# Hyperbolic attention stage of a four-layer GNN: transposed one-hot matrices from ScalarE instead of TensorE transposes, PSUM sums doubled

## Chip, cores and metric

One core of one Trainium2 chip. The metric is the device time of one execution in microseconds (us), the median of the runs shown. Before: 9775.68 us, median of 3 runs (9775.22 to 9775.8).

## What is computed

12,500 nodes with 64 features, 212,500 edges sorted by destination. Four graph layers follow each other, each on `relu(layernorm(x))` and added to `x`: a softmax aggregation with edge features (layer 0), a mean aggregation (layer 1), a hyperbolic attention (layer 2) and a relational attention with 8 edge types (layer 3). The change is in layer 2, whose edge part is

```
row, col = edge_index                        # src, dst
u, v = -hh[row], hh[col]                     # hyperbolic node vectors
rn = norm of the Moebius sum of u and v      # per edge
e  = -2/sqrt(c) * arctanh(clip(sqrt(c)*rn, 1e-8, 0.98))
attention = softmax of e over the edges of one row
att_log_h = segment_sum(attention * log_h[col], row)
```

The kernel takes the softmax without the maximum: for each edge `exp(e)` is a power of `(1-q)/(1+q)`, and 64 weighted numerators and one denominator are summed per row node and divided later.

## The kernel before

The program is a sequence of stages, one after the other: set-up, the softmax edges of layer 0, its end (which also sorts the edges by their `src` node), the mean edges, their end, the hyperbolic edges (`hyperbolic_edges`, from L1147), their end, the softmax edges of layer 3, its end. The three other edge stages have the same form as this one: GpSimd (POOL) gathers rows of a table by indirect DMAs, 8 per step, and the other engines work on them.

**The hyperbolic stage.** The sorted edges lie in NT = 1840 tiles of 128, each of which belongs to one block of 128 nodes. An edge's record in `lists` is 256 times (other node's row) plus a local place, 1 to 128, within its block (0 for padding). A chunk is BT = 8 tiles; there are CHB = 230 chunks. Buffers have SLOTS = 4 slots. For each chunk:

- SP (`load_blocks`, L1202): reads 8 block numbers into registers (L1205) and issues 8 DMAs (L1208), each the 128 rows of 65 floats of a block, into `near`. It waits until `expand` of the chunk four earlier is done.
- POOL (L1216 to L1225): 8 indirect DMAs (L1223), each 128 rows of 130 floats of the other node, into `rows_d`. It waits until `multiplied` of the chunk four earlier. Its code is written out for all chunks.
- DVE `compare` (L1340): one-hot matrices `hot` (edge x place), two instructions of 128x512.
- PE `turn_hot` (L1248): 8 transposes of `hot` into the PSUM tile `ps_hot`; ACT `move` (L1282) copies them to `hot_t`.
- PE `expand` (L1255): 8 matmuls `hot_t` x `near` into `ps_src`, which gives each edge its own node's vector. An fp32 matmul shows as two MATMUL records.
- DVE `differ` (L1348): product and difference with the gathered rows. ACT `square`, DVE `distances`, ACT `root`, DVE `ratios`, ACT `weigh` (Ln, Exp): the weight of each edge. The three functions of ACT each have an ACT_TABLE_LOAD ahead.
- DVE `messages` (L1378): gathered rows times weight. PE `add_up` (L1238): 8 matmuls `hot` x messages into `ps_sum`, then `multiplied`.
- DVE `runs` (L1383): 8 instructions that carry a running sum from tile to tile (it restarts where the block changes). ACT `store` (L1294) writes `run` to `run_g`.

**The order.** A helper (`steps`, L431) writes each engine's program: in step s it emits the listed stages in the listed order, each for chunk s minus its lag. The orders are:

```
PE : add_up(s-3), expand(s-1), turn_hot(s)
ACT: square(s-2), root(s-2), weigh(s-2), move(s), store(s-3)
DVE: differ(s-2), messages(s-3), compare(s), distances(s-2), ratios(s-2), runs(s-3)
```

`slot_free(eng, sem, c, ago=n)` makes the engine wait until the named work is done for chunk c-n. `add_up` waits with `ago=1` until the running sums of the chunk before are taken (there is one `ps_sum`).

Ahead of the loop, PE turns the records (L1234), DVE splits them into row numbers `idx_d` and places `loc` (L1331 to L1337), and POOL may start its gathers after the first half (`u_step` 3).

Of the kernel before, what the change touches and what calls it, by code (L numbers as in the profile page):

```python
# [18 lines left out]
F32 = mybir.dt.float32  # L19
BF16 = mybir.dt.bfloat16  # L20
# [55 lines left out]
def build(nc, x, src, dst, edge_attr, edge_type, w0a, b0a, gamma, beta, w0b, b0b, scale0,  # L76
          w1, b1, w2, c2, w3, al3, ar3, b3, out):
    with ExitStack() as whole:
# [6 lines left out]
        block_g = dram("block_g", (NT,), I32)  # L85
        goes_g = dram("goes_g", (NT,), F32)
        final_g = dram("final_g", (BLOCKS * P,), I32)
        run_g = dram("run_g", ((NT + 1) * P, ACC2), F32)
# [28 lines left out]
        bins = sb("bins", [P, BLOCKS], BF16)  # L117
        cat = sb("cat", [P, PARTS, BLOCKS + PC], F32)
        record = sb("record", [P, PER], F32)
        c_cols = sb("c_cols", [P, 8], F32)  # L120
# [91 lines left out]
        recs = lists[:, 0:TALL * P].rearrange("p (q n) -> p q n", n=P)  # L212
        minus_low = lists[:, 0:PER]
        base = sb("base", [P, PARTS, BLOCKS], F32, sorting)
        count_b = sb("count_b", [P, 2, HOT], BF16, counts)
# [931 lines left out]
        def hyperbolic_edges(c_col, inv_sqrt_c):  # L1147

            with nc.cleanup_on_exit(), ExitStack() as ctx:
# [6 lines left out]
                def sem(name):  # L1156
# [7 lines left out]
                idx_d = buf("idx_d", [P, NT], I32)  # L1164
                loc = buf("loc", [P, NT])
                near = buf("near", [P, SLOTS, BT, D + 1])
                rows_d = buf("rows_d", [P, SLOTS, BT, ROW2])
# [10 lines left out]
                ps_place = psum("ps_place", [P, W])  # L1178
                ps_hot = psum("ps_hot", [P, 2, W])
                ps_src = psum("ps_src", [P, 2, W])  # L1180
                ps_sum = psum("ps_sum", [P, 2, W])
                got_near, got_rows, put = ([sem(f"{n}{b}") for b in range(SLOTS)] for n in ("got_near", "got_rows", "put"))
                upright, got_map, placed, spread, cleared, split, compared, turned, moved, expanded, apart, squared, spaced, rooted, bounded, \
                    weighed, messaged, multiplied, ran, u_step, c_turn, d_step, r_step, l_step, issue, issue_a, pe_turn = (sem(n) for n in (
                        "upright got_map placed spread cleared split compared turned moved expanded apart squared spaced rooted bounded "
                        "weighed messaged multiplied ran u_step c_turn d_step r_step l_step issue issue_a pe_turn").split())
# [5 lines left out]
                def by_halves(a):  # L1192
                    return a.rearrange("p (t k) f -> p t k f", t=2)

                with nc.Block() as block:
                    @block.sync
                    def _(sp):
                        sp.dma_start(block_s[:, :], block_g.rearrange("(a n) -> a n", a=1)).then_inc(got_map, 16)
                        sp.dma_start(goes_on[:, :], goes_g.rearrange("(a n) -> a n", a=1).broadcast_to([P, NT])).then_inc(got_map, 16)
                        sp.wait_ge(got_map, 32)  # L1200

                        def load_blocks(c, b, r):  # L1202
                            slot_free(sp, expanded, c, ago=SLOTS)
                            sp.sem_inc(issue, 1)
                            _, blocks = nc.values_load_multi_w_load_instructions(  # L1205
                                block_s[0:1, bass.ds(c * BT, BT)], engines=(mybir.EngineType.SP,), min_val=0, max_val=BLOCKS - 1)
                            for k, at in enumerate(blocks):
                                sp.dma_start(near[:, b, k, :], table2[bass.ds(at * P, P), 0:D + 1]).then_inc(got_near[b], 16)  # L1208

                        steps(sp, CHB, (0, load_blocks))  # L1210

                    @block.gpsimd
                    def _(pool):
                        pool.iota(place[:, :], pattern=[[1, P]], base=1, channel_multiplier=0,
                                  allow_small_or_imprecise_dtypes=True).then_inc(placed, 1)

                        for c in range(CHB):
# [10 lines left out]
                    def _(pe):  # L1228
# [8 lines left out]

                        def add_up(c, b, r):  # L1238
                            pe.wait_ge(messaged, c + 1)
                            slot_free(pe, ran, c, each=BT, ago=1)  # L1240
                            pe.sem_inc(pe_turn, 1)
                            for k in range(BT):
                                mm = nc.tensor.matmul(ps_sum[:, k // HB, (k % HB) * ACC2:(k % HB + 1) * ACC2], hot[:, b, k, :],  # L1243
                                                      rows_d[:, b, k, D + 1:ROW2], start=True, stop=True)
# [60 lines left out]
                    def _(dve):  # L1305
# [17 lines left out]
                        for t in range(2):  # L1323
# [13 lines left out]
                            v.tensor_copy(loc[:, at], loc_i[:, 0:n]).then_inc(u_step, 1)  # L1337
                            dve.wait_ge(u_step, 3 * t + 3)

                        def compare(c, b, r):  # L1340
# [42 lines left out]
                        def runs(c, b, r):  # L1383
                            dve.wait_ge(multiplied, c + 1)
                            slot_free(dve, put[b], r, each=16, ago=1)
                            for k in range(BT):
                                slot_free(dve, ran, c * BT + k if isinstance(c, int) else c * BT + k, ago=1)
                                before = run[:, b, k - 1, :] if k else run[:, (b - 1) % SLOTS, BT - 1, :]
                                v.scalar_tensor_tensor(run[:, b, k, :], before, goes_on[:, bass.ds(c * BT + k, 1)],  # L1389
                                                       ps_sum[:, k // HB, (k % HB) * ACC2:(k % HB + 1) * ACC2], ALU.mult, ALU.add) \  # L1390
# [869 lines left out]
```

## Time and profile before

| | |
|---|---|
| median of the runs | 9775.68 us |
| span of the profiled execution | 11897.1 us |
| hyperbolic stage in it, first to last gather | 5934.7 to 8973.3 us |
| busy shares over the span | PE 52%, DVE 60%, ACT 41%, POOL 59% |
| mean granted TensorE clock | 0.636 of 2.4 GHz |

The profiled execution has no time of its own beside its span, and the span is 22% longer than the median of the runs without the profiler. Its engine times (what one instruction takes) and its waits have to be read apart for that reason. DMA issues, register and branch instructions are not counted as busy; MATMUL records have modelled ends.

### The profile page before, as it was taken

The page shows a single profiled execution, that of the slowest core. Times are in us where ns is not written, and L with a number is a line of the kernel's source. Part 1 is how long each engine was busy: PE and PEld are TensorE (multiplying, and loading weights), DVE is VectorE, ACT ScalarE, POOL GpSimd, SP SyncE. Part 2 cuts the span into 40 slices and gives each one's busy share as a digit, 9 for nine tenths or more (in the row PEclk, how much of TensorE's full clock was granted, in tenths as well). Part 3 has the DMA queues.
Part 4 walks back from the last instruction along what each step waited for, and adds up shares of the span by engine and source line. Part 5 has one row for each costly group of instructions (what it writes and reads, how often), then busy time and mean ns, then how long its engine had stood idle before and what let it go on. Part 6 is the DMA issues. An engine that isn't in the chain of part 4 may idle for free. (4 is left out here: it accounts for less than half of the span.)

```text
span 11897.1 us, 122808 instructions
## 1 busy us (share of the span) xinstructions
PE 6205.5 (52%) x28151; PEld 5446.9 (46%) x28151; DVE 7097.6 (60%) x14671; ACT 4900.8 (41%) x10378; POOL 7035.0 (59%) x7381
## 2 busy tenths in 40 slices
PE   3444444434255555551366666666665555555552
PEld 2444444432255555551356666666664344444441
DVE  5666666666455555531655555555555577777775
ACT  4555555532155555550244444444444222222221
POOL 5666666654666666667055555555554666666665
PEclk7667676665577777775555555555556666666665
DMA  5444444443222222222133444444444444444442
GB/s 117 112 111 111 111 110 110 110 89 130 55 56 57 56 56 56 57 55 20 32 78 79 81 81 80 80 82 80 80 81 135 106 116 115 115 116 113 116 114 78
DMA packets 1475564, 1051.26 MB, mean 88 GB/s; under 512 B 1027429, under 2 KB 1192798, under 8 KB 1474097
## 3 DMA queue, kind: packets, MB, share of 16 engines
q0 software_dynamic: 235520, 312.13, 14.7%
q1 hardware_dynamic: 842054, 371.05, 13.2%
q10 hardware_dynamic: 397557, 363.20, 9.4%
q8 instruction: 162, 2.65, 0.1%
q14 instruction: 271, 2.22, 0.1%
HBM read 574.49 MB, written 471.02 MB: 88 GB/s over the span
## 5 line engine op out<-in xcount | busy, mean ns | idle before, releaser
L1223 POOL DMA_INDIRECT h_rows_d<-table,h_idx_d x1840 | 1755.3, 954 | 1292.5 <-PE h_ps_sum L1243 698.0
L616 POOL DMA_INDIRECT rows<-table,idx_all x1664 | 1569.9, 943 | 974.7 <-issue 460.9
L1006 POOL DMA_INDIRECT m_rows<-table,idx_all x1664 | 1570.8, 944 | 877.4 <-issue 454.6
L616 POOL DMA_INDIRECT rows<-table3s,idx_all x1664 | 1570.0, 943 | 855.0 <-issue 475.8
L1036 PE MATMUL m_ps_sort<-m_hot_high,m_hot_low 128*128 128x224 f32 x3328 | 1050.4, 495 | 950.4 <-issue 793.0
L1036 PEld LDWEIGHTS m_ps_sort<-m_hot_high,m_hot_low 128*128 128x128 f32 x3328 | 916.0, 281 | 1056.0 <-issue 911.3
L1243 PE MATMUL h_ps_sum<-h_rows_d,h_hot 128*128 128x65 f32 x3680 | 831.3, 417 | 605.1 <-DVE h_rows_d L1380 354.6
L1243 PEld LDWEIGHTS h_ps_sum<-h_rows_d,h_hot 128*128 128x128 f32 x3680 | 794.8, 328 | 689.6 <-issue 689.6
L863 ACT ACTIVATE ex<-ex 128x512 f32<-128x512 f32 x416 | 261.9, 630 | 2010.3 <-issue 1060.6
L1261 PE MATMUL h_ps_src<-h_near,h_hot_t 128*128 128x65 f32 x3680 | 837.8, 419 | 405.9 <-DMA h_near<-table 218.0
L1261 PEld LDWEIGHTS h_ps_src<-h_near,h_hot_t 128*128 128x128 f32 x3680 | 804.1, 331 | 433.4 <-issue 432.5
L1099 DVE TENSOR_TENSOR_SCAN m_sums<-m_same_b,m_sums,m_ps_rows 128x512 f32<-128x512 bf16 x208 | 266.2, 1280 | 1049.7 <-issue 888.2
L808 PE MATMUL ps_score<-ident,wide 128*128 128x128 f32 x1664 | 431.8, 441 | 842.7 <-issue 490.5
L808 PEld LDWEIGHTS ps_score<-ident,wide 128*128 128x128 f32 x1664 | 370.5, 328 | 1041.7 <-issue 628.8
L1285 ACT ACTIVATE h_hot_t<-h_ps_hot 128x1024 f32<-128x1024 f32 x230 | 235.3, 1023 | 1483.3 <-DMA at_first<-m_zeros 1364.7
L778 PE MATMUL ps_count<-hot_high,hot_low 128*128 128x98 bf16 x1664 | 163.4, 268 | 1281.1 <-issue 948.1
L820 PE MATMUL ps_out<-ident,sums 128*128 128x128 f32 x3328 | 750.3, 400 | 48.5 <-DVE sums L694 27.9
L778 PEld LDWEIGHTS ps_count<-hot_high,hot_low 128*128 128x128 bf16 x1664 | 120.7, 129 | 1376.1 <-issue 1014.1
L820 PEld LDWEIGHTS ps_out<-ident,sums 128*128 128x128 f32 x3328 | 642.1, 224 | 92.3 <-issue 62.3
L1074 ACT ACTIVATE m_hot_low<-m_hot_low,record,m_slope 128x128 f32<-128x128 f32 x1664 | 660.0, 480 | 6.1
L1389 DVE SCALAR_TENSOR_TENSOR h_run<-h_run,h_goes_on,h_ps_sum 128x65 f32<-128x65 f32 x1840 | 519.0, 282 | 232.8 <-PE h_ps_sum L1243 5.4
L1138 DVE SCALAR_TENSOR_TENSOR m_junk<-cat,m_ps_base 128x98 f32<-128x98 f32 (+61 forms) x1664 | 593.7, 420 | 88.1 <-issue 48.7
(441 smaller groups left out, 15639.0 us busy)
## 6 DMA issues: line engine op xcount, KB each, us to landing
scan<-out_e ACTq DMA_DIRECT2D x832, 256.0 KB
h_near<-table SPq DMA_DIRECT2D x1840, 32.5 KB
run_g<-h_run ACTq DMA_DIRECT2D x230, 260.0 KB
part_b<-part SPq DMA_DIRECT2D x832, 64.0 KB
max_b<-top ACTq DMA_DIRECT2D x416, 128.0 KB
scan<-m_out_e SPq DMA_DIRECT2D x416, 128.0 KB
attr<-in_edge_attr SPq DMA_DIRECT2D x415, 128.0 KB
h_rows_d<-table,h_idx_d POOLq DMA_INDIRECT x1840
```

The lines of the kernel that those rows point to most:

```text
L616: pool.indirect_dma_start(out=rows[:, b, k, h * GW:(h + 1) * GW], out_offset=None, in_=table3s.rearrange("n (q f) -> (n q) f", f=HEADS) if ...
L778: mm = nc.tensor.matmul(ps_hist, hot_low[:, b % 2, g, :], hot_high[:, b % 2, g, :], start=False, stop=c == STEPS - 1 and g == PARTS - 1)
L808: nc.tensor.matmul(ps_score[:, c % SCORES, k::TILES], wide[:, b % 2, k, :], ident[:, :], start=False, stop=k == TILES - 1)
L820: mm = nc.tensor.transpose(ps_out[:, j, k * P:(k + 1) * P], sums[:, b % 2, j, k::TILES], ident[:, :])
L1006: pool.indirect_dma_start(out=rows[:, b, k, h * D:(h + 1) * D], out_offset=None, in_=table1, in_offset=bass.IndirectOffsetOnAxis(ap=idx_al ...
L1036: nc.tensor.matmul(ps_sort[:, 0:SORTED], hot_low[:, w % 2, j, :], hot_high[:, w % 2, j, :], start=n == 0, stop=n == PC - 1).then_inc(place ...
L1074: ins = a.activation(hot_low[:, w % 2, j, :], hot_low[:, w % 2, j, :], ACT.Relu, bias=record[:, at:at + 1], scale=slope[:, at:at + 1])
L1138: v.scalar_tensor_tensor(junk[:, at % 4, 0:BLOCKS + n], cat[:, p, 0:BLOCKS + n], cat[:, p, BLOCKS + n:BLOCKS + n + 1], ps_base[:, 0:BLOCKS ...
L1223: pool.indirect_dma_start(out=rows_d[:, b, k, :], out_offset=None, in_=table2, in_offset=bass.IndirectOffsetOnAxis(ap=idx_d[:, c * BT + k: ...
L1243: mm = nc.tensor.matmul(ps_sum[:, k // HB, (k % HB) * ACC2:(k % HB + 1) * ACC2], hot[:, b, k, :], rows_d[:, b, k, D + 1:ROW2], start=True, ...
L1261: mm = nc.tensor.matmul(ps_src[:, k // HB, (k % HB) * (D + 1):(k % HB + 1) * (D + 1)], hot_t[:, b % 2, k * P:(k + 1) * P], near[:, b, k, : ...
L1389: v.scalar_tensor_tensor(run[:, b, k, :], before, goes_on[:, bass.ds(c * BT + k, 1)], ps_sum[:, k // HB, (k % HB) * ACC2:(k % HB + 1) * AC ...
```

## The change

`hot_t` is no longer the transposed `hot`. The places of all edges are written once to DRAM as bf16 (`loc_g`, edge after edge); for each chunk SP loads its 1024 places to all 128 partitions (one DMA with a source of one 2 KB row, 256 KB in all), and ACT builds the transposed one-hot itself: Square(place of the edge - place of the partition), then Relu(1 - that). The 8 transposes, `ps_hot` in the loop, and the copy out of it are gone. Ahead of the loop DVE makes the bf16 places in the layout of `lists` (three instructions of 1792 columns and three of 128), before the first `compare`, and SP waits for them, writes them with two DMAs and waits for these.

The PSUM banks that come free make `ps_sums` double, chunk by chunk; `add_up` waits for the running sums of two chunks before (`ago=2`, the default), and now also for `compare`; `runs` and `store` go from lag 3 to lag 4. The tiles `cat` and `record` are moved to a scope that ends before the stage, so that its buffers fit.

The new orders:

```
PE : add_up(s-3), expand(s-1)
ACT: square(s-2), root(s-2), weigh(s-2), spread_hot(s), store(s-4)
DVE: differ(s-2), messages(s-3), compare(s), distances(s-2), ratios(s-2), runs(s-4)
SP : load_loc(s), load_blocks(s)
```

```diff
+        loc_g = dram("loc_g", (NT * P,), BF16)
...
+                loc_b = buf("loc_b", [P, SLOTS, BT * P], BF16)
+                tall_loc = loc_b[:, 0:2, :].rearrange("p s n -> p (s n)")[:, 0:TALL * P].rearrange("p (q n) -> p q n", n=P)
+                tall_i = buf("tall_i", [P, TALL * P], I32)
+                minus_place = buf("minus_place", [P, 1])
...
-                ps_hot = psum("ps_hot", [P, 2, W])
                 ps_src = psum("ps_src", [P, 2, W])
-                ps_sum = psum("ps_sum", [P, 2, W])
+                ps_sums = psum("ps_sums", [P, 4, W])
+                ps_hot = ps_sums[:, 0:2, :]
...
+                def sum_of(b, k):
+                    return ps_sums[:, 2 * (b % 2) + k // HB, (k % HB) * ACC2:(k % HB + 1) * ACC2]
...
                         sp.wait_ge(got_map, 32)
+                        whole_q, rest_q = NT // P, NT % P
+                        sp.wait_ge(t_step, 6)
+                        sp.dma_start(loc_g[0:whole_q * P * P].rearrange("(q t n) -> t q n", t=P, n=P), tall_loc[:, 0:whole_q, :]).then_inc(kept_loc, 16)
+                        sp.dma_start(loc_g[whole_q * P * P:NT * P].rearrange("(t n) -> t n", n=P), tall_loc[0:rest_q, whole_q, :]).then_inc(kept_loc, 16)
+                        sp.wait_ge(kept_loc, 32)
+
+                        def load_loc(c, b, r):
+                            slot_free(sp, moved, c, ago=SLOTS)
+                            sp.dma_start(loc_b[:, b, :], loc_g[bass.ds(c * (BT * P), BT * P)].rearrange("(a n) -> a n", a=1)
+                                         .broadcast_to([P, BT * P])).then_inc(got_loc[b], 16)
...
-                        steps(sp, CHB, (0, load_blocks))
+                        steps(sp, CHB, (0, load_loc), (0, load_blocks))
...
                         def add_up(c, b, r):
+                            pe.wait_ge(compared, c + 1)
                             pe.wait_ge(messaged, c + 1)
-                            slot_free(pe, ran, c, each=BT, ago=1)
+                            slot_free(pe, ran, c, each=BT)
...
-                        def turn_hot(c, b, r):
-                            pe.wait_ge(compared, c + 1)
-                            slot_free(pe, moved, c, ago=1)
-                            pe.sem_inc(pe_turn, 1)
-                            for k in range(BT):
-                                mm = nc.tensor.transpose(ps_hot[:, k // HB, (k % HB) * P:(k % HB + 1) * P], hot[:, b, k, :], ident[:, :])
-                            mm.then_inc(turned, 1)
...
-                        steps(pe, CHB, (3, add_up), (1, expand), (0, turn_hot))
+                        steps(pe, CHB, (3, add_up), (1, expand))
...
-                        def move(c, b, r):
-                            act.wait_ge(turned, c + 1)
+                        def spread_hot(c, b, r):
+                            act.wait_ge(got_loc[b], r * 16 + 16)
                             slot_free(act, expanded, c)
-                            a.activation(hot_t[:, b % 2, :].rearrange("p (t n) -> p t n", t=2), ps_hot[:, :, :], ACT.Copy).then_inc(moved, 1)
+                            a.activation(hot_t[:, b % 2, :], loc_b[:, b, :], ACT.Square, bias=minus_place[:, :]).then_inc(blurred, 1)
+                            act.wait_ge(blurred, c + 1)
+                            a.activation(hot_t[:, b % 2, :], hot_t[:, b % 2, :], ACT.Relu, scale=-1.0, bias=1.0).then_inc(moved, 1)
...
-                        steps(act, CHB, (2, square), (2, root), (2, weigh), (0, move), (3, store))
+                        act.wait_ge(numbered, 1)
+                        steps(act, CHB, (2, square), (2, root), (2, weigh), (0, spread_hot), (4, store))
...
+                        for m, (parts, cols) in enumerate(((slice(0, P), slice(0, whole)), (slice(0, rest), slice(whole, whole + P)))):
+                            v.tensor_copy(tall_i[parts, cols], lists[parts, cols]).then_inc(t_step, 1)
...
-                        steps(dve, CHB, (2, differ), (3, messages), (0, compare), (2, distances), (2, ratios), (3, runs))
+                        steps(dve, CHB, (2, differ), (3, messages), (0, compare), (2, distances), (2, ratios), (4, runs))
```

## Rows read from the trace of the kernel before

**Rows 1.** Head of the page.
```profile
span 11897.1 us, 122808 instructions
```

**Rows 2.** Page, part 5: the gathers (count, busy, mean ns; idle before, releaser).
```profile
L1223 POOL DMA_INDIRECT h_rows_d<-table,h_idx_d x1840 | 1755.3, 954 | 1292.5 <-PE h_ps_sum L1243 698.0
L616 POOL DMA_INDIRECT rows<-table,idx_all x1664 | 1569.9, 943 | 974.7 <-issue 460.9
L1006 POOL DMA_INDIRECT m_rows<-table,idx_all x1664 | 1570.8, 944 | 877.4 <-issue 454.6
L616 POOL DMA_INDIRECT rows<-table3s,idx_all x1664 | 1570.0, 943 | 855.0 <-issue 475.8
```

**Rows 3.** Busy by stretch: PE, PEld, DVE, ACT, POOL, PEclk, DMA share, GB/s.
```profile
6000.00:7000.00 1000.00, 673.66 (x3017) 636.74 (x3016) 547.52 (x1740) 462.08 (x604) 577.85 (x606) 0.50 0.41 81
```

**Rows 4.** Groups by line, 6000 to 8950 us (223 chunks).
```profile
L1252 PE MATMUL h_ps_hot<-ident,h_hot 128*128 128x128 f32 x1784 | 426.0, 417 | 0.0
...
L1280 ACT ACT_TABLE_LOAD x222 | 284.8, 1283 | 3.9
L1285 ACT ACTIVATE h_hot_t<-h_ps_hot 128x1024 f32<-128x1024 f32 x222 | 227.1, 1023 | 1415.3 <-DMA at_first<-m_zeros 1312.1 <-PE h_ps_hot L1252 60.5 <-issue 42.7
...
L1361 DVE TENSOR_REDUCE h_dist<-h_diff 128x8 f32<-128x512 f32 x222 | 151.9, 684 | 645.3 <-ACT h_diff L1276 579.2 <-issue 66.1
```

**Rows 5.** Timeline of one period: start, us, engine, line, idle before.
```profile
7401.91 0.69 DVE L1361 TENSOR_REDUCE h_dist<-h_diff 128x8 f32<-128x512 f32 x1 [4.61 <-issue]
...
7404.91 3.20 DVE L1389 SCALAR_TENSOR_TENSOR h_run<-h_run,h_goes_on,h_ps_sum 128x65 f32<-128x65 f32 x8
7404.99 1.91 PE L1252 MATMUL h_ps_hot<-ident,h_hot 128*128 128x128 f32 x8
...
7408.08 0.17 DVE L1352 TENSOR_TENSOR h_prod<-h_ps_src,h_rows_d 128x8 f32<-128x8 f32 x1
...
7408.76 0.69 DVE L1380 TENSOR_TENSOR h_rows_d<-h_rows_d,h_weight 128x520 f32<-128x520 f32 x1
...
7409.37 1.28 DVE L1344 TENSOR_TENSOR h_hot<-h_ps_place,h_loc 128x512 f32<-128x512 f32 x2
...
7409.69 3.65 PE L1243 MATMUL h_ps_sum<-h_rows_d,h_hot 128*128 128x65 f32 x16 [2.79 <-DVE h_rows_d L1380]
...
7411.49 1.02 ACT L1285 ACTIVATE h_hot_t<-h_ps_hot 128x1024 f32<-128x1024 f32 x1 [4.55 <-DMA at_first<-m_zeros]
...
7412.41 0.62 ACT L1276 ACTIVATE h_diff<-h_diff 128x512 f32<-128x512 f32 x1
...
7413.14 3.62 PE L1261 MATMUL h_ps_src<-h_near,h_hot_t 128*128 128x65 f32 x16
...
7414.81 0.94 POOL L1223 DMA_INDIRECT h_rows_d<-table,h_idx_d  x1 [2.04 <-PE h_ps_sum L1243]
...
7417.86 0.30 ACT L1292 ACTIVATE h_weight<-h_ratio,c_cols 128x8 f32<-128x8 f32 x1
```

**Rows 6.** Instructions of line L1208 (SP): min/median/max ns.
```profile
L1208 SPq FUSED_REGOPS  x1840: 2/46/1395, 5933.8 to 8980.0; - x184
...
L1208 SPq DMA_DIRECT2D h_near<-table x1840: 2/332/1394, 5933.9 to 8980.1; - x184
```

**Rows 7.** Timeline of SP from 7399 us.
```profile
7402.82 37.31 SPq L1208 DMA_DIRECT2D h_near<-table  x23
```

**Rows 8.** Timeline of the stage's start.
```profile
5935.97 1.08 POOL L1223 DMA_INDIRECT h_rows_d<-table,h_idx_d  x1 [0.30 <-issue]
...
5936.75 0.71 DVE L1337 CAST h_loc<-h_loc_i 128x816 f32<-128x816 int32 x1
...
5942.09 3.65 PE L1261 MATMUL h_ps_src<-h_near,h_hot_t 128*128 128x65 f32 x16 [1.16 <-issue]
...
5973.54 0.94 POOL L1223 DMA_INDIRECT h_rows_d<-table,h_idx_d  x1 [0.30 <-issue]
```

**Rows 9.** Groups by line, mean stage (3200 to 5300 us).
```profile
L1074 ACT ACTIVATE m_hot_low<-m_hot_low,record,m_slope 128x128 f32<-128x128 f32 x1618 | 641.8, 480 | 6.0
```

More of the change, by code:

```diff
@@ L117, in build @@
         bins = sb("bins", [P, BLOCKS], BF16)
-        cat = sb("cat", [P, PARTS, BLOCKS + PC], F32)
-        record = sb("record", [P, PER], F32)
         c_cols = sb("c_cols", [P, 8], F32)
@@ L213, in build @@
         minus_low = lists[:, 0:PER]
+        record = sb("record", [P, PER], F32, sorting)
+        cat = sb("cat", [P, PARTS, BLOCKS + PC], F32, sorting)
         base = sb("base", [P, PARTS, BLOCKS], F32, sorting)
@@ L1178, in hyperbolic_edges @@
                 ps_place = psum("ps_place", [P, W])
-                ps_hot = psum("ps_hot", [P, 2, W])
                 ps_src = psum("ps_src", [P, 2, W])
-                ps_sum = psum("ps_sum", [P, 2, W])
-                got_near, got_rows, put = ([sem(f"{n}{b}") for b in range(SLOTS)] for n in ("got_near", "got_rows", "put"))
-                upright, got_map, placed, spread, cleared, split, compared, turned, moved, expanded, apart, squared, spaced, rooted, bounded, \
+                ps_sums = psum("ps_sums", [P, 4, W])
+                ps_hot = ps_sums[:, 0:2, :]
+                got_loc, got_near, got_rows, put = ([sem(f"{n}{b}") for b in range(SLOTS)] for n in ("got_loc", "got_near", "got_rows", "put"))
+                t_step, kept_loc, numbered, blurred, upright, got_map, placed, spread, cleared, split, compared, moved, expanded, apart, squared, spaced, rooted, bounded, \
                     weighed, messaged, multiplied, ran, u_step, c_turn, d_step, r_step, l_step, issue, issue_a, pe_turn = (sem(n) for n in (
-                        "upright got_map placed spread cleared split compared turned moved expanded apart squared spaced rooted bounded "
+                        "t_step kept_loc numbered blurred upright got_map placed spread cleared split compared moved expanded apart squared spaced rooted bounded "
                         "weighed messaged multiplied ran u_step c_turn d_step r_step l_step issue issue_a pe_turn").split())
@@ L1215, in _ @@
                                   allow_small_or_imprecise_dtypes=True).then_inc(placed, 1)
+                        pool.iota(minus_place[:, :], pattern=[[1, 1]], base=-1, channel_multiplier=-1,
+                                  allow_small_or_imprecise_dtypes=True).then_inc(numbered, 1)
                         for c in range(CHB):
@@ L1238, in add_up @@
                         def add_up(c, b, r):
+                            pe.wait_ge(compared, c + 1)
                             pe.wait_ge(messaged, c + 1)
-                            slot_free(pe, ran, c, each=BT, ago=1)
+                            slot_free(pe, ran, c, each=BT)
                             pe.sem_inc(pe_turn, 1)
                             for k in range(BT):
-                                mm = nc.tensor.matmul(ps_sum[:, k // HB, (k % HB) * ACC2:(k % HB + 1) * ACC2], hot[:, b, k, :],
+                                mm = nc.tensor.matmul(sum_of(b, k), hot[:, b, k, :],
                                                       rows_d[:, b, k, D + 1:ROW2], start=True, stop=True)
                             mm.then_inc(multiplied, 1)
-                        def turn_hot(c, b, r):
-                            pe.wait_ge(compared, c + 1)
-                            slot_free(pe, moved, c, ago=1)
-                            pe.sem_inc(pe_turn, 1)
-                            for k in range(BT):
-                                mm = nc.tensor.transpose(ps_hot[:, k // HB, (k % HB) * P:(k % HB + 1) * P], hot[:, b, k, :], ident[:, :])
-                            mm.then_inc(turned, 1)
                         def expand(c, b, r):
@@ L1338, in _ @@
                             dve.wait_ge(u_step, 3 * t + 3)
+                        whole, rest = NT // P * P, NT % P
+                        tall = tall_loc[:, :, :].rearrange("p q n -> p (q n)")
+                        for m, (parts, cols) in enumerate(((slice(0, P), slice(0, whole)), (slice(0, rest), slice(whole, whole + P)))):
+                            v.tensor_copy(tall_i[parts, cols], lists[parts, cols]).then_inc(t_step, 1)
+                            dve.wait_ge(t_step, 3 * m + 1)
+                            v.tensor_scalar(tall_i[parts, cols], tall_i[parts, cols], 255, None, ALU.bitwise_and).then_inc(t_step, 1)
+                            dve.wait_ge(t_step, 3 * m + 2)
+                            v.tensor_copy(tall[parts, cols], tall_i[parts, cols]).then_inc(t_step, 1)
                         def compare(c, b, r):
@@ L1389, in runs @@
                                 v.scalar_tensor_tensor(run[:, b, k, :], before, goes_on[:, bass.ds(c * BT + k, 1)],
-                                                       ps_sum[:, k // HB, (k % HB) * ACC2:(k % HB + 1) * ACC2], ALU.mult, ALU.add) \
+                                                       sum_of(b, k), ALU.mult, ALU.add) \
                                     .then_inc(ran, 1)
-                        steps(dve, CHB, (2, differ), (3, messages), (0, compare), (2, distances), (2, ratios), (3, runs))
+                        steps(dve, CHB, (2, differ), (3, messages), (0, compare), (2, distances), (2, ratios), (4, runs))
         def scatter_runs(pool, sem):
```

## The prediction

> **What bounds the kernel now.** I read the head of the page first: the span is 11897.1 us [rows 1], the median of the runs 9775.68 us, so the profiled execution holds 2121 us that the runs do not. Which of its times are the profiler's decides this case.
>
> Next the gathers [rows 2]. Busy and idle before them add up to 3047.8 us here (13.25 us for each of 230 chunks), 2544.6, 2448.2 and 2425.0 us in the other three edge stages: 10465.6 us for 6832 gathers, and 1431.5 us for all the rest. While POOL waits for nothing, its gathers follow each other evenly: from the 2nd at 5935.97 to the 32nd at 5973.54 are 30 intervals, 1.252 us each [rows 8], so 10.0 us per chunk. At that pace the four stages take 6832 x 1.252 = 8554 us, and waits are 10465.6 - 8554 = 1912 us. The measured 9775.68 leaves 1222 us for the rest, less than the 1431.5 us it has in the trace. I conclude that the runs without the profiler have next to none of POOL's waits: POOL paces all four stages, this one at 10.0 us per chunk (230 x 10.0 = 2304 us against 3048 traced).
>
> Then the stage itself. In 1000 us PE is busy 674, DVE 548, ACT 462, POOL 578, the clock is at its lower level (0.50, 1.2 GHz), the DMA engines are busy 0.41 [rows 3]. Nobody is full, so I look for the loop that closes slowest. ACT's copy has 1415 us of idle time ahead of it and DVE's reduction 645 us, put down to ACT [rows 4]. The timeline [rows 5] shows why: the transposes start at 7404.99 and last 1.91 us by their (modelled) records, yet the copy starts at 7411.49; POOL resumes only at 7414.81, after `add_up`. SP's 23 loads take 37.31 us, 1.62 us each [rows 7], though a median issue is 332 ns behind 46 ns of register work [rows 6]: 8 x 1.62 = 13.0 us, the whole traced period. PE's completions and SP's queue are late in a way that DVE's, ACT's and POOL's own times (0.94 us per gather early and late) are not. By the sum above most of that is absent from the runs.
>
> **Without those waits**, from [rows 5]: DVE needs 8.74 us from the start of L1361 at 7401.91 to the end of L1344 (7409.37 + 1.28), with no wait in it; one period of its work. PE before: 1.91 + 3.65 + 3.65 = 9.2 us. ACT: 5.75 us from L1276 (7412.41) to the end of L1292 (7418.16), plus the copy, 6.8 us. Because the copy also holds back `square`, DVE and PE share a loop of about 9.25 us. All are below POOL's 10.0.
>
> **The change, part by part.**
>
> Removed: 8 transposes per chunk, 1.91 us of PE. What covered them was POOL's 0.8 us of slack over PE's 9.2; PE's loop becomes `differ` and `messages` on DVE (7408.08 to 7409.45, 1.4 us), 0.2 us of handoff and 7.3 us of matmuls, 8.9 us. The next bound below POOL is then DVE's 8.74.
>
> ACT: the copy of 1.02 us goes; Square with a per-partition bias and Relu come. No row has 1024 columns with such a bias. Below: the copy's 1.02. Above: 128 columns with two per-partition operands take 0.48 us [rows 9], where 0.62 and 1.02 for 512 and 1024 columns give 0.32 for 128; so 0.16 more, 1.18. I take 1.1, Relu 1.02, handoff 0.1: 2.2 us, ACT's loop 8.0 us, under 10.0. `Relu` behind `Square` and a copy has no table load in the mean stage (L1074 is that Relu, [rows 9]); were there one, 1.28 us [rows 4], 9.3 us, still under.
>
> Double sums and `runs` a chunk later: `add_up` no longer waits for the running sums, DVE no longer for `add_up`. 0 in the sum, since POOL covers both; 0.4 us per chunk if POOL did not.
>
> SP: one more DMA per chunk, with a wait on `moved` of four chunks before, which is long past; queued behind it are the 8 block loads, and PE's `expand` waits for those. An unhindered issue is 0.33 us plus register work, about 0.5 us, beside POOL's 10.0: 0. With the traced pace 1.62 us (the slower rival). The 256 KB it moves add to some 80 GB/s [rows 3] about 25 GB/s at 10 us per chunk, on engines 0.41 busy: bounds 0 and, if the gathers' landing were delayed by more than the chunk of lead they have, some 0.1 us per chunk; I take 0.
>
> Start: POOL starts where it did (its `u_step` 3 comes before the new work). DVE's three instructions over 1792 columns cost at most 0.71 x 1792/816 = 1.56 us each [rows 8], with the small ones 5.2 us. SP then writes and reads back, two round trips of at most 4 us each (the first eight block loads, from 5933.9 at 0.5 us each [rows 6], were issued by 5938 and used at 5942.09 [rows 8]). `expand` of chunk 0 moves from 5942 to 5956 at the latest. From its start to the end of `add_up` 0 are 3.65 + 0.8 + 5.75 + 1.4 + 3.65 = 15.3 us, about 5972, and POOL needs it at 5974.8. Bounds 0 and 10 us; I take 2.
>
> Here a rule speaks against the change. The row shows that gathers beside DVE's integer work take 1.08 us and not 0.94 [rows 8], so 0.14 us for each overlapping one, 0.4 us once. The Trainium skill (SBUF — State Buffer, SBUF: two separate sides) says that a DVE copy between SBUF tiles locks the GpSimd cores out of the descriptor writing for its whole length. By it the new copies would cost POOL up to 4.7 us once, and the sum would be 9782 us; the trace shows a far weaker effect.
>
> End: `runs` of the last chunk comes a step later, but `add_up` of it is what it waits for in both: 0.
>
> Sum: 230 x (10.0 - 10.0) + 2 = +2 us on 9775.68: **9778 us**. Against the profiled execution itself the steady term is open, since its period is set by the waits above.
>
> **Rivals.**
>
> *Some of POOL's waits are real (faster).* The 1.252 us per gather may itself be shorter without the profiler; then the measured total leaves room for waits on `add_up`, 3.2 us per chunk in the trace. For it: POOL waits in this stage in nearly every chunk (698.0 us put down to `add_up` [rows 2]), and the rest of the trace need only shrink by 15% for the other reading, which is just possible. Price: from 0.35 us per chunk (the 9.25 loop to 8.9) to 1 us, 80 to 230 us; middle 150, 9625 us. If all 744 us of waits went (3048 - 2304), 9032, but the total speaks against that. The Trainium skill (Runtime: NRT & Kernel Launch, The ~15µs preamble/postamble breakdown) has a fixed gap of 6.2 us between profile and execution; by it the traced waits would all be real. The trace disagrees, 2121 us.
>
> *SP becomes the bound (slower).* SP's loads fill the traced period. If SP is slowed in the runs too, so that it and not POOL sets 10 us, the ninth DMA at the head of each chunk's queue adds at least its issue, 0.5 us, 115 us in all: 9890 us; at the traced 1.62 us it would be 373. It decides from the point where eight loads and the block numbers take over 9.5 us; unhindered the loads take about 4 us (8 x 0.5). Against it: the same total that leaves POOL no waits.
>
> *It doesn't take the work away.* The transposed one-hot needs no data from PE, so the transposes do go; but that PE was late because of them is only the record's order. Then nothing changes: it is the forecast's number.
>
> **Chances.** Forecast (POOL paces before and after) 0.48 with its own range 9760 to 9795; faster rival 0.35; SP 0.12; other slowdowns (ACT's loop, the transfers, a start of 10 us or more) 0.05, about 9810. About 0.2%, 20 us, is what a measurement tells from no change. So faster 0.35, same 0.48, slower 0.17. The range reaches down to 9580, which takes in the faster rival but for its far third, and up to 9810, which leaves out SP's case: 0.48 + 0.25 + 0.05, about 8 in 10.
>
> **What would show it.** Right: in the changed kernel's trace the three other edge stages are as before, gathers still 1.25 us apart within a chunk, and the run time within 20 us though PE has 8 MATMUL records fewer of 40 per chunk here. ACT's two instructions at 1.1 and 1.02 us with no table load; `runs` with no wait. In a trace whose SP loads still take 1.62 us the traced period may even grow to 9 x 1.62 = 14.6 us; that would speak for SP only if the run time grew too. Wrong: a measured gain of 80 us or more means that the runs had waits of POOL that I took for the profiler's.

## The result and the profile after

| | median of the runs (us) | lowest to highest | runs |
|---|---|---|---|
| before | 9775.45 | 9771.44 to 9775.8 | 8 |
| after | 9800.56 | 9798.32 to 9805.55 | 8 |

The ratio is 1.0028, 95% interval [1.0018, 1.0037]: the changed kernel is 25 us slower. The forecast was 9778 us. The experiments ran on three other chips, and each is compared with the kernel before on its own chip: 9788.78 us on the first of them, 9790.7 on the second, 9787.39 on the third. The changed kernel ran again on the second: 9811.68 us, 1.0022 [1.0013, 1.0031].

The page of the changed kernel: its head, and the gathers of the four edge stages (count, busy, mean ns; idle before, releaser), which answer to [rows 1, 2]:

```profile
span 9803.8 us, 120156 instructions
...
L1243 POOL DMA_INDIRECT h_rows_d<-table,h_idx_d x1840 | 1779.7, 967 | 568.5 <-issue 560.6
L617 POOL DMA_INDIRECT rows<-table,idx_all x1664 | 1570.4, 944 | 572.1 <-issue 506.9
L617 POOL DMA_INDIRECT rows<-table3s,idx_all x1664 | 1570.4, 944 | 518.9 <-issue 506.9
L1007 POOL DMA_INDIRECT m_rows<-table,idx_all x1664 | 1571.7, 945 | 507.1 <-issue 507.1
```

This profiled execution took 9805.55 us, next to its span of 9803.8, so its waits are those of the runs. Nothing holds POOL: 560.6 us of "issue" are the 0.305 us after each of 1839 gathers. But a gather of this stage takes 967 ns in the mean, against 944 in the other three.

To compare, I needed a trace of the kernel before that isn't 22% too long, so the unchanged kernel ran again:

> The kernel before, unchanged, for a trace whose span is near its run time. If POOL paced the stage before (the prediction's ground), its 1840 gathers take 2298 to 2345 us from first to last, 8 of them 10.0 to 10.2 us. If the extra 25 us lie in this stage, the changed kernel's 2340.3 us stand against some 2315 here, with gathers of about 0.95 us mean instead of 0.967; if both stages are equal, the loss is at the seams of the stage or in other stages. The rival that waits for add_up are real expects over 2350 us here, with idle times of POOL named after add_up.

It took 9787.89 us. The same lines of its page:

```profile
span 9786.2 us, 122808 instructions
...
L1223 POOL DMA_INDIRECT h_rows_d<-table,h_idx_d x1840 | 1761.9, 958 | 569.0 <-issue 560.6
L616 POOL DMA_INDIRECT rows<-table,idx_all x1664 | 1570.3, 944 | 573.0 <-issue 506.6
L616 POOL DMA_INDIRECT rows<-table3s,idx_all x1664 | 1570.3, 944 | 518.3 <-issue 506.8
L1006 POOL DMA_INDIRECT m_rows<-table,idx_all x1664 | 1571.5, 944 | 507.2 <-issue 507.2
```

The idle time of [rows 2], 1292.5 us, is 569.0 here, and the 698.0 us put down to `add_up` are gone. The difference of the traces is in the first line alone: 1779.7 - 1761.9 = 17.8 us of busy time, and the spans differ by 17.6. So the loss is not a wait. The gathers themselves got longer. (The two traces come from two chips. Outside this stage they agree within 0.2 us, 7463.5 and 7463.7. But on the chip of the result the kernel before was 13 us faster than on this one, and there is no trace of it there that isn't 22% too long: where the other 7 of the 25 us lie stays open.)

Which ones? Taking the k-th gather of each chunk together, all have a mean of 0.94 or 0.95 us in both kernels but the third: 1.055 us before, 1.125 after. 230 x 0.07 = 16 us, and the start adds most of the rest (below). One chunk of each shows it. The timeline of the changed kernel (start, us, engine, line):

```profile
5660.88 0.94 POOL L1243 DMA_INDIRECT h_rows_d<-table,h_idx_d  x1 [0.30 <-issue]
5661.30 0.17 DVE L1377 TENSOR_TENSOR h_prod<-h_ps_src,h_rows_d 128x8 f32<-128x8 f32 x1 [1.57 <-DMA h_rows_d<-table,h_idx_d]
...
5661.98 0.69 DVE L1405 TENSOR_TENSOR h_rows_d<-h_rows_d,h_weight 128x520 f32<-128x520 f32 x1
5662.13 1.36 POOL L1243 DMA_INDIRECT h_rows_d<-table,h_idx_d  x1 [0.30 <-issue]
```

And of the kernel before:

```profile
6006.63 0.94 POOL L1223 DMA_INDIRECT h_rows_d<-table,h_idx_d  x1 [0.30 <-issue]
6006.71 0.17 DVE L1352 TENSOR_TENSOR h_prod<-h_ps_src,h_rows_d 128x8 f32<-128x8 f32 x1 [1.22 <-DMA h_rows_d<-table,h_idx_d]
...
6007.39 0.69 DVE L1380 TENSOR_TENSOR h_rows_d<-h_rows_d,h_weight 128x520 f32<-128x520 f32 x1
6007.88 1.02 POOL L1223 DMA_INDIRECT h_rows_d<-table,h_idx_d  x1 [0.30 <-issue]
```

`differ` starts when the last gather of a chunk has landed (the releaser in the bracket; the landing is read from the start of `differ` throughout); `messages`, with both inputs in SBUF (`rows_d`, `weight`), follows it 0.68 us later, and is still at work when POOL starts the third gather of the next chunk. The later it started, the longer that gather: beside `messages` for 0.20 us it took 1.02, for 0.54 us 1.36. Over all chunks in which `messages` starts within the second gather, by the start of `messages` after the start of the second gather (mean length above 0.944 us of the third, number of chunks in brackets; the last column is from an experiment below):

| start of `messages` | before | after | with a 64-column delay |
|---|---|---|---|
| 0.6 to 0.7 us | 0.00 (10) | 0.01 (8) | |
| 0.7 to 0.8 | 0.08 (106) | 0.07 (67) | 0.09 (4) |
| 0.8 to 0.9 | 0.15 (107) | 0.16 (60) | 0.18 (68) |
| 0.9 to 1.0 | 0.24 (5) | 0.26 (43) | 0.26 (145) |
| 1.0 to 1.1 | | 0.35 (21) | 0.34 (11) |
| 1.1 to 1.25 | | 0.40 (20) | |

One curve for all kernels; the change moved chunks along it. The median start went from 0.80 to 0.85 us, the 95th percentile from 0.88 to 1.15. That is the landing: from the end of the eighth gather to `differ` are 1.67 us before and 1.72 after in the median, 1.75 and 2.03 at the 95th percentile (chunks 11 to 220, without the start and the end of the stage).

Work on DVE as such doesn't do it. The kernel before, 1.3 us later:

```profile
6009.19 0.68 DVE L1361 TENSOR_REDUCE h_dist<-h_diff 128x8 f32<-128x512 f32 x1
6009.20 0.94 POOL L1223 DMA_INDIRECT h_rows_d<-table,h_idx_d  x1 [0.30 <-issue]
```

The reduction, with one input in SBUF, lies across the start of this gather as long as `messages` takes, here and in 223 of the 224 chunks from the sixth to the last but one, for 0.67 us in the mean, and the gather stays at 0.94 us.

What the change was made for did happen. Busy time in a stretch of 1000 us (PE, PEld, DVE, ACT, POOL, PEclk, DMA share, GB/s), changed kernel:

```profile
5200.00:6200.00 1000.00, 694.57 (x3149) 678.77 (x3148) 711.53 (x2264) 717.96 (x887) 759.83 (x788) 0.50 0.59 131
```

and the kernel before, run again:

```profile
5200.00:6200.00 1000.00, 859.04 (x3960) 822.34 (x3960) 717.13 (x2279) 608.23 (x793) 758.39 (x793) 0.51 0.56 106
```

PE is relieved of 165 us in 1000 at the same clock level, and what it gained it waits: the waits from 5100 to 7200 us, changed kernel (waiter, releaser, total us, times, longest),

```profile
PE h_ps_sums L1264 <- DVE h_rows_d L1405: 642.6, 206, 3.5
POOL h_rows_d L1243 <- issue: 503.3, 1651, 0.3
...
DVE h_prod L1377 <- DMA h_rows_d<-table,h_idx_d: 273.5, 207, 1.7
```

and before:

```profile
ACT h_hot_t L1285 <- PE h_ps_hot L1252: 589.6, 208, 2.9
POOL h_rows_d L1223 <- issue: 507.6, 1665, 0.3
...
PE h_ps_sum L1243 <- DVE h_rows_d L1380: 293.1, 208, 3.3
DVE h_prod L1352 <- DMA h_rows_d<-table,h_idx_d: 266.9, 208, 1.5
```

### The profile page after: what moved, and what is told of

It reads as the page before. It is cut to its first block and busy times, and to the rows that moved or that the text cites. A ratio compares the mean times of both kernels' runs of the same rounds, so it can differ in the third digit from the quotient of the medians.

```text
span 9803.8 us, 120156 instructions
## 1 busy us (share of the span) xinstructions
PE 5677.6 (58%) x26311; PEld 5020.2 (51%) x26311; DVE 7091.5 (72%) x14677; ACT 5183.5 (53%) x10608; POOL 7122.1 (73%) x7382
## 5 line engine op out<-in xcount | busy, mean ns | idle before, releaser
L1243 POOL DMA_INDIRECT h_rows_d<-table,h_idx_d x1840 | 1779.7, 967 | 568.5 <-issue 560.6
L1037 PE MATMUL m_ps_sort<-m_hot_high,m_hot_low 128*128 128x224 f32 x3328 | 929.7, 451 | 620.9 <-DVE m_hot_high L1131 537.7
L1264 PE MATMUL h_ps_sums<-h_rows_d,h_hot 128*128 128x65 f32 x3680 | 838.7, 419 | 705.7 <-DVE h_rows_d L1405 695.3
L1264 PEld LDWEIGHTS h_ps_sums<-h_rows_d,h_hot 128*128 128x128 f32 x3680 | 802.1, 330 | 742.3 <-issue 742.3
L1037 PEld LDWEIGHTS m_ps_sort<-m_hot_high,m_hot_low 128*128 128x128 f32 x3328 | 817.2, 251 | 704.6 <-DVE m_hot_high L1131 570.6
L789 PE MATMUL ps_score<-ident,rows 128*128 128x128 f32 x1664 | 534.2, 423 | 819.0 <-DMA rows<-table,idx_all 668.3
L789 PEld LDWEIGHTS ps_score<-ident,rows 128*128 128x128 f32 x1664 | 428.2, 315 | 855.2 <-issue 855.1
L1414 DVE SCALAR_TENSOR_TENSOR h_run<-h_run,h_goes_on,h_ps_sums 128x65 f32<-128x65 f32 x1840 | 518.6, 282 | 240.7 <-issue 12.5
L821 PE MATMUL ps_out<-ident,sums 128*128 128x128 f32 x3328 | 635.5, 353 | 19.7 <-DVE sums L695 19.7
L821 PEld LDWEIGHTS ps_out<-ident,sums 128*128 128x128 f32 x3328 | 584.4, 220 | 21.9 <-DVE sums L695 21.9
L675 DVE TENSOR_TENSOR_SCAN top<-part_b,top,ps_score 128x512 f32<-128x512 bf16 x416 | 530.8, 1276 | 0.0
```

What stands on the lines that cost most here:

```text
L675: v.tensor_tensor_scan(out=top[:, q, 1:W + 1], data0=part_b[:, b, :], data1=ps_score[:, c % SCORES, :], initial=top[:, 1 - q, W:W + 1], op ...
L789: nc.tensor.matmul(ps_score[:, c % SCORES, k::TILES], rows[:, b, k, :], ident[:, :], start=True, stop=False)
L821: mm = nc.tensor.transpose(ps_out[:, j, k * P:(k + 1) * P], sums[:, b % 2, j, k::TILES], ident[:, :])
L1037: nc.tensor.matmul(ps_sort[:, 0:SORTED], hot_low[:, w % 2, j, :], hot_high[:, w % 2, j, :], start=n == 0, stop=n == PC - 1).then_inc(place ...
L1243: pool.indirect_dma_start(out=rows_d[:, b, k, :], out_offset=None, in_=table2, in_offset=bass.IndirectOffsetOnAxis(ap=idx_d[:, c * BT + k: ...
L1264: mm = nc.tensor.matmul(sum_of(b, k), hot[:, b, k, :], rows_d[:, b, k, D + 1:ROW2], start=True, stop=True)
```

## The experiments

The theory: `messages` holds up the gather whose start it overlaps, and the place loads make it overlap further. It has two halves, the hold and the cause of the delay, and each was tried alone.

**Without the place loads.** Only the first four chunks' places are loaded and then used again by all, so the own-node vectors of the other chunks are wrong; ACT's two instructions and all else stay.

```diff
 def load_loc(c, b, r):
-    slot_free(sp, moved, c, ago=SLOTS)
+    if not (isinstance(c, int) and c < SLOTS):
+        return
...
-    act.wait_ge(got_loc[b], r * 16 + 16)
+    act.wait_ge(got_loc[b], 16)
```

> The changed kernel with the place loads of the first four chunks only; the other 226 chunks use these again, so their own-node vectors are wrong; all instructions but 226 DMAs of 256 KB stay. Theory A (a DVE instruction with both inputs in SBUF, messages at L1405, lies beside the third gather of each chunk and lengthens it from 0.94 to 1.125 us): no change, 9795 to 9802 us, third gather still 1.12. Theory B (the added transfers slow the gathers or their descriptors): about 9775 us, third gather back at 0.95.

9787.48 us, ratio to before 1.0 [0.9991, 1.0009]. The third gather is at 1.048 us, the landing at 1.66 us in the median and 1.74 at the 95th percentile, both as before; the total of DVE's waits for it:

```profile
DVE h_prod L1378 <- DMA h_rows_d<-table,h_idx_d: 256.3, 209, 1.4
```

Theory A alone, for which nothing should change, and theory B, which has no part for `messages`, are both incomplete: without the transfers `messages` still lengthens the third gather, by as much as before. The changed kernel didn't run on this chip, so its loss is taken from the two chips on which it did, 25 and 21 us. The loss comes with the place loads (the edit drops the transfers with their issues and waits on SP), and not with ACT's work, the double sums or the order.

**Weights in PSUM.** The same edit in both kernels gives `messages` one input in PSUM.

```diff
-                weight = buf("weight", [P, 2, BT])
...
+                weight = psum("ps_weight", [P, W])[:, 0:2 * BT].rearrange("p (t k) -> p t k", t=2)
```

In the changed kernel:

> The changed kernel with the weights in the free eighth PSUM bank, so that messages reads one input from SBUF and one from PSUM; nothing else. Theory A: the third gather falls to 0.944, 230 x 0.18 = 41 us less, 9755 to 9765 us, below both kernels. Theory B: no change, 9795 to 9802 us.

In the kernel before:

> The kernel before with the weights in PSUM. Theory A: its gathers lose what messages costs them; if that is as much as in the changed kernel, 41 us, 9735 us; if the kernel before loses less, because messages falls between gathers there, between 9735 and 9770 us. Theory B: no change, 9770 to 9778 us.

9764.52 us (0.9974 [0.9964, 0.9985]) and 9762.93 us (0.9974 [0.9964, 0.9984]). The gathers' lines in the changed kernel's page:

```profile
span 9764.3 us, 120156 instructions
...
L1243 POOL DMA_INDIRECT h_rows_d<-table,h_idx_d x1840 | 1737.6, 944 | 568.6 <-issue 560.3
```

and in the other's:

```profile
L1223 POOL DMA_INDIRECT h_rows_d<-table,h_idx_d x1840 | 1736.4, 944 | 569.0 <-issue 560.7
```

In the kernel before `messages` stays where it was in time, 0.80 us after the start of the second gather in the median, and still lies across the start of the third:

```profile
6008.52 0.69 DVE L1380 TENSOR_TENSOR h_rows_d<-h_rows_d,h_ps_weight 128x520 f32<-128x520 f32 x1
6008.94 0.94 POOL L1223 DMA_INDIRECT h_rows_d<-table,h_idx_d  x1 [0.30 <-issue]
```

So it is the input and not the phase. In the changed kernel the landing is later (median 2.31 us, on another chip than the 1.72), and `messages` starts in the third gather in 176 chunks; it lies across the start of a gather in only 60, and these are not lengthened either. All gathers are at 944 ns in both kernels, at every start of `messages`, and the place loads cost nothing more. The two now differ by 1.6 us, the 2 us that I had given to the start. Both are faster than either kernel of the case, by 24 and 26 us against before.

**The changed kernel again, and twice the transfers.** A second load of 224 KB per chunk goes into a tile that the stage doesn't use, and ACT waits for it too.

```diff
 def load_loc(c, b, r):
...
+    sp.dma_start(T[0:112, b * 8:(b + 1) * 8, :].rearrange("p b f -> p (b f)"),
+                 goes_g[0:W].rearrange("(a n) -> a n", a=1).broadcast_to([112, W])).then_inc(got_x[b], 16)
```

The unedited one:

> The changed kernel, unchanged, on the chip that runs the next three, for their base. 18 to 26 us over the kernel before; third gather of a chunk 1.11 to 1.14 us (1.055 in the kernel before).

With two transfers:

> The changed kernel with a second transfer of the place loads' kind in each chunk (112 partitions of one 2 KB row, 224 KB, into a tile that is idle here; ACT waits for it too). Theory A+B (the transfers delay the landing of a chunk's last gather, differ and messages start later, and messages then reaches further into the third gather): median landing to differ grows by some 0.05 us and its late tail more (95% at 2.03 us now), third gather 1.2 to 1.3 us, stage 2360 to 2390 us, 20 to 50 us slower than the changed kernel. Pure theory A, in which the transfers play no part: no change. If the transfers slowed the descriptor writing itself, all eight gathers would be longer, not the third alone.

9811.68 us (1.0022 [1.0013, 1.0031]; third gather 1.155) and 9789.74 us (0.9997 [0.9988, 1.0006]). That expectation failed, in sign: more traffic was faster. The waits of the second kernel say why:

```profile
DVE h_prod L1380 <- DMA h_rows_d<-table,h_idx_d: 248.4, 154, 4.7
```

The landing went to about 3.5 us in the median, so `messages` starts anywhere from the second gather (21 chunks) over the third (82) to the fourth (114), often past the stretch in which it holds up the next one, and the lengthening spreads thinly (third to fifth gather 0.973, 1.005, 0.981). I had read the theory as "more delay, more loss"; it is a matter of phase.

**Messages ahead of differ.**

```diff
-steps(dve, CHB, (2, differ), (3, messages), (0, compare), (2, distances), (2, ratios), (4, runs))
+steps(dve, CHB, (3, messages), (2, differ), (0, compare), (2, distances), (2, ratios), (4, runs))
```

> The changed kernel with messages ahead of differ in DVE's order, so that it no longer waits for the landing and starts some 1.4 us earlier, at about the start of the first gather of a chunk. Theory A (a gather whose descriptor writing coincides with messages is held up for the overlap): the third gather is back at 0.944; the first one is longer by up to 0.69 us, so from 40 us faster (if it falls into the gap) to 120 us slower than the changed kernel. Theory B: third gather stays at 1.125 us, no change of time.

9788.74 us (0.9998 [0.9989, 1.0007]), 23 us under the changed kernel. `messages` now starts in the eighth gather in 136 chunks, and the first gather of a chunk takes the loss, with a mean of 1.023 us; the third is at 0.951, as theory A has it.

**The place load behind the block loads** in SP's order, `(0, load_blocks), (0, load_loc)`:

> The changed kernel with the place load behind the eight block loads in SP's order instead of ahead of them. SP runs as far ahead as the slots allow, so the same 256 KB move some 4 us later in the period. Theory A+B: if the transfer then no longer coincides with the landing of the last gather, landing to differ returns to 1.67 us median with 95% under 1.8, third gather 1.05 to 1.06, 16 us faster than the changed kernel; if it coincides more, slower. Pure theory A: no change.

9813.68 us (1.0021 [1.0012, 1.003]), the same as the changed kernel. So the place in SP's queue doesn't matter: the landing stays late (1.79 us in the median) and the third gather is at 1.15 us.

**Delays of a known length, in the kernel before.** No loads, no new work on ACT; only one copy from PSUM on DVE ahead of `messages`. A short one should cost, a long one should gain.

```diff
+                spare = buf("spare", [P, 64])
...
 def messages(c, b, r):
+    v.tensor_copy(spare[:, :], ps_place[:, 0:64])
     dve.wait_ge(weighed, c + 1)
```

> The kernel before, with a copy of 64 columns from PSUM ahead of messages on DVE (no place loads, no new ACT work). Theory (messages, with two SBUF inputs, holds up the gather whose start it overlaps): messages starts about 0.25 us later, 1.05 instead of 0.80 us after the start of the second gather; the third gather goes from 1.055 to 1.25 to 1.30 us, 45 to 55 us in all, about 9838 us if before is 9790. Rival (the loss of the changed kernel is the extra traffic, or engines' time): no gather changes and the time is that of before within 5 us, since DVE has slack under POOL's 10 us.

With 448 columns instead of 64:

> The same with a copy of 448 columns, some 0.6 us, more than twice the delay. Theory: messages now starts some 0.15 us after the start of the third gather, and overlaps the start of none; the third gather goes back to 0.944 us and the time falls by 25 us below before, to about 9765, although the DVE has 0.6 us more to do per chunk. Rival (a later messages costs by its lateness, or DVE's load on the port costs): slower than with 64 columns, or as before.

And 64 columns with the weights in PSUM:

> The 64-column copy together with the weights in PSUM. Theory: with one input in PSUM messages holds up no gather at any place, so the delay costs nothing: all gathers 0.944 us, 25 us below before, within 4 us of the kernel before with weights in PSUM. Rival (the delay costs in another way): as much above that one as the 64 columns cost above before.

Measured: 9817.71 us (1.0031 [1.0019, 1.0042]), 9762.97 us (0.9975 [0.9965, 0.9984]) and 9760.84 us (0.9974 [0.9964, 0.9984]). The timeline with 64 columns:

```profile
6004.06 0.21 DVE L1380 COPY h_spare<-h_ps_place 128x64 f32<-128x64 f32 x1
6004.19 0.69 DVE L1382 TENSOR_TENSOR h_rows_d<-h_rows_d,h_weight 128x520 f32<-128x520 f32 x1
...
6004.47 1.23 POOL L1224 DMA_INDIRECT h_rows_d<-table,h_idx_d  x1 [0.30 <-issue]
```

and with 448:

```profile
6009.45 0.94 POOL L1224 DMA_INDIRECT h_rows_d<-table,h_idx_d  x1 [0.31 <-issue]
...
6010.69 0.94 POOL L1224 DMA_INDIRECT h_rows_d<-table,h_idx_d  x1 [0.30 <-issue]
...
6010.81 0.69 DVE L1382 TENSOR_TENSOR h_rows_d<-h_rows_d,h_weight 128x520 f32<-128x520 f32 x1
```

The short copy moved `messages` by 0.13 us in the median (0.80 to 0.925), not by the 0.25 that I had put down, hence 30 us and not 45 to 55; the third gather went from 1.055 to 1.176, 230 x 0.121 = 28 us. The long one moved it past the start of the third gather, and a DVE with 0.6 us more to do per chunk gave a kernel 24 us faster. With the weights in PSUM the short delay costs nothing. The hold and its dependence on the phase are shown. That the place loads delay the landing is shown too, by the run without them; in what way they do is not.

## Why the prediction was right and wrong

**POOL paces the stages, and the waits in the first trace weren't in the runs: right.** The clean traces have no wait of POOL in the loop, and the other three edge stages take 2077 to 2078 us each, which is 1664 gathers at 1.249 us. The faster rival, that some of the waits were real or the 1.252 us too long, falls with it.

**The relief of PE is worth nothing: right.** The transposes are gone, 165 us in 1000 of PE's time, so it is not that the change didn't do what it says. With the weights in PSUM, where `messages` holds up nothing, the changed kernel and the one before differ by 1.6 us, less than the runs of either scatter: the relief, ACT's new work and the double sums together are worth nothing. The other steps are covered by POOL too. ACT's two instructions, for which I took 1.1 and 1.02 us, in the groups of the changed kernel (5100 to 7200 us):

```profile
L1298 ACT ACTIVATE h_hot_t<-h_loc_b,h_minus_place 128x1024 f32<-128x1024 bf16 x207 | 234.3, 1132 | 0.0
L1300 ACT ACTIVATE h_hot_t<-h_hot_t 128x1024 f32<-128x1024 f32 x207 | 218.6, 1056 | 6.6
```

There is no table load ahead of either.

**SP as the bound: fell.** SP's DMAs in the changed kernel, block loads and place loads (min/median/max ns):

```profile
L1226 SPq DMA_DIRECT2D h_near<-table x1840: 332/333/1133, 4932.2 to 7225.0; - x184
```

```profile
L1217 SPq DMA_DIRECT2D h_loc_b<-loc_g x230: 332/333/432, 4928.7 to 7215.1; - x115
```

Eight block loads take 4.05 us (below) and not the 13 of the first trace, and moving the place load in the queue changed nothing.

**The start: 2 us taken, about 1.5 measured.** Timeline of the changed kernel:

```profile
4920.35 1.34 POOL L1243 DMA_INDIRECT h_rows_d<-table,h_idx_d  x1 [0.30 <-issue]
4920.48 1.09 DVE L1359 CAST h_tall_i<-lists 128x1792 int32<-128x1792 f32 x1
4921.61 1.09 DVE L1361 TENSOR_SCALAR h_tall_i<-h_tall_i 128x1792 int32<-128x1792 int32 x1
4922.00 1.95 POOL L1243 DMA_INDIRECT h_rows_d<-table,h_idx_d  x1 [0.30 <-issue]
4922.74 1.09 DVE L1363 CAST h_loc_b<-h_tall_i 128x1792 bf16<-128x1792 int32 x1
...
4932.17 4.05 SPq L1226 DMA_DIRECT2D h_near<-table  x8
...
4937.65 2.58 PE L1274 MATMUL h_ps_src<-h_near,h_hot_t 128*128 128x65 f32 x11 [20.46 <-DMA h_near<-table]
```

The two gathers beside the 1792-column instructions are 0.40 and 1.01 us longer than 0.944: together 1.41, between the 0.4 us that I took from [rows 8] and the up to 4.7 us by the rule. Here the DVE instructions have one input, and input and output lie in SBUF. Each of the two gathers ends 0.12 us after such an instruction ends (4921.57 and 4923.83), and the first of them had started 0.13 us ahead of that instruction. So two inputs in SBUF are not the only form that holds up a gather; how these do it was not tried. `expand` of chunk 0 starts 20.0 us after the first gather, before 7.4 ([rows 8] and the table), 12.6 us later, where I allowed 14; POOL never waited for it. The end, taken as 0: from the last gather to the first one of the next stage are 26.3 us before and 23.8 after.

**The step that failed is the steady term, "230 x (10.0 - 10.0)".** I took the gather as a constant that DVE could touch only at the start. The pace of [rows 8], 1.252 us, comes from 30 intervals of the first four chunks, before the first `messages`. In the loop the stage takes 2322.5 us before, 10.1 us per chunk and not 10.0, of which 25 us are the long third gathers; after, they are 42 us. The transfers, bounded by 0 and 0.1 us per chunk and taken as 0, cost 0.07 in the profiled execution: inside the bound, though by another way. I asked if landings could be late by more than the chunk of lead; with the place loads they were late by 0.05 us in the median and 0.28 at the 95th percentile, and that was enough to lengthen the gather that POOL, the bound, was about to start.

The row spoke first: gathers of 1.08 us beside DVE's work [rows 8]. The Trainium skill (SBUF — State Buffer, SBUF: two separate sides) has the rule that I left unused beside the one I weighed: a DVE instruction with two SBUF inputs contends with a GpSimd operation that reads SBUF, and whichever starts first keeps the shared port for its whole length. In the same section the Trainium skill infers that a `tensor_tensor` does not hold up the descriptors of a DMA from the GpSimd queue; the runs show that it does, 1.36 us for 0.94. They agree that two SBUF inputs do it and that one in PSUM ends it (weights in PSUM), and that it depends on which started first. They don't agree on the whole length for the gather: a `messages` that starts within one takes its usual 0.69 us and holds up nothing. Had I tried the rule on `messages` in [rows 5], I would have asked what shifts DVE against POOL, since that moves the bound.

The time lay in the range (9580 to 9810), and that is in part luck. It missed the forecast's own 9760 to 9795 by 6 us, and at 25 us from before it missed the 20 us that were to show the forecast right. The sign, slower by over 0.2%, had the smallest chance, and it came by none of the three rivals: SP's case had the sign with another mechanism. Nearest are the transfers among the other slowdowns, 0.05 at about 9810 us, but I had POOL waiting for late landings there, and it never waited.

## What to carry to other kernels

When gathers on GpSimd set the pace, work taken off TensorE is worth nothing, as here, but a long DVE instruction with two SBUF inputs is a possible cost, by where it falls against the start of a gather; with one input in PSUM the stage no longer depended on the phase. Only `messages` was tried; the conversions between SBUF tiles at the start cost too, with one input. Look at the gathers by their place in the chunk, since a mean of 967 ns against 944 is all that a page shows of it. And when a profiled execution is far longer than the runs, take another before arguing from its waits.

## What was unexpected of the hardware

- The lengthening is less than the overlap, by a constant: 0.54 us beside `messages` gave 0.42 (1.36 - 0.94), 0.20 gave 0.08. In five traces it is the overlap less 0.13 us in the mean of every class from 0.1 to 0.7 us of overlap. So the first 0.13 us of a gather seem not to be held up.
- What counts is which starts first, to some 0.03 us. A `messages` that starts 0.0 to 0.2 us after the gather (206 chunks of the 448-column kernel) lengthens neither it nor the next. In the 14 chunks of this kernel in which it starts just ahead of the gather, 11 are ahead by up to 0.03 us: the gather stays at 0.94 us and `messages` itself takes 0.74 to 0.76 us, not 0.69. In the three that are ahead by 0.04 us `messages` takes 0.69 and the gather 1.46. What exactly is locked, the reading of the row numbers or something else, was not tried.
- More traffic made the kernel faster (the two transfers, 22 us), through the phase: the lengthened gathers, 0.03, 0.06 and 0.04 us over 0.944 against 0.21, account for some 19 of it.
- The same program gave a span of 11897.1 us in one profiled execution and 9786.2 in another. The Trainium skill (Runtime: NRT & Kernel Launch, The ~15µs preamble/postamble breakdown) has the profile 6.2 us longer than the execution whatever the kernel. Here the span is 1.7 us shorter than the execution where both are known (9786.2 and 9787.89; 9803.8 and 9805.55), and in the first trace it is 2121 us longer than the median of the runs; the profile's time in the Trainium skill may be another than this span.
- Still open: how the place loads delay the landing of gathers that run on another queue, at a DMA share of only 0.59, and why the changed kernel's time varied from 9796 to 9823 us between runs on the second of the other chips, where before varied by 9 us.
